# A bias row added by VectorE instead of by TensorE products, in a layer of attention and routed feed-forward

## What was changed

For the first seven of the eight tiles the pair of bias products is gone; the last of the 32 pairs of matmuls closes the sum in the bank. The bias arrives as 128 equal rows in float (512 KB instead of a row of 2 KB in another type), and VectorE multiplies it by gb once. After its two multiplications of a tile VectorE adds this to the tile, and only then counts the tile as done. For the eighth tile the pair of bias products stays as it was, from a copy of one row of the bias that VectorE makes in another place. Eight semaphores of early loads are used again for later ones, with thresholds to match (wq and hw1 become wq_hw1, ow and hw2 become ow_hw2); these renamings are left out below.

```diff
-    d("lb2", [1, D]); d("hb2", [1, D])
+    d("lb2", [1, D]); d("hb2", [128, D])
...
-    T["hb2b"] = T["h2x"].bitcast(BF16)[0:1, 0:1024]
+    T["hb2b"] = T["cvt"][0:1, :]
+    T["hb2f"] = T["h2x"]
...
     e.wait_ge(S["hh"], NCH)
-    e.dma_start(T["hb2b"], T["hb2"]).then_inc(S["hb2"], 16)
+    e.dma_start(T["hb2f"], T["hb2"]).then_inc(S["hb2"], 16)
...
+    def heavy_bias():
+        e.wait_ge(S["hb2"], 16)
+        e.wait_ge(S["l_w2"], NCH)
+        e.tensor_copy(T["hb2b"], T["hb2f"][0:1, :]).then_inc(S["hb_row"], 1)
+        e.wait_ge(S["hb_row"], 1)
+        e.tensor_tensor(T["hb2f"], T["hb2f"], T["GBb2"], ALU.mult).then_inc(S["hb_all"], 1)
+
     def heavy_out(n):
...
         e.tensor_tensor(hf[:, 0:512], pa, T["GBb2"][:, 0:512], ALU.mult)
-        e.tensor_tensor(hf[:, 512:1024], pb, T["GBb2"][:, 512:1024], ALU.mult).then_inc(S["h_ev"], 1)
+        m = e.tensor_tensor(hf[:, 512:1024], pb, T["GBb2"][:, 512:1024], ALU.mult)
+        if n == NG - 1:
+            m.then_inc(S["h_ev"], 1)
+            return
+        m.then_inc(S["hb_own"], 1)
+        e.wait_ge(S["hb_own"], n + 1)
+        e.wait_ge(S["hb_all"], 1)
+        e.tensor_tensor(hf, hf, T["hb2f"], ALU.add).then_inc(S["h_ev"], 1)
 
     for n in range(4, NG):
         stage_heavy(n)
+    heavy_bias()
     for n in range(NG):
         heavy_out(n)
...
             lhs = T["gTh"][b][:, t * 128:(t + 1) * 128]
-            e.matmul(pa, lhs, T["v_hw2b"][:, b * 1024: b * 1024 + 512], start=(b == 0), stop=False)
-            e.matmul(pb, lhs, T["v_hw2b"][:, b * 1024 + 512:(b + 1) * 1024], start=(b == 0), stop=False)
-        e.matmul(pa, T["ones1b"], T["hb2b"][:, 0:512], start=False, stop=True)
-        e.matmul(pb, T["ones1b"], T["hb2b"][:, 512:1024], start=False, stop=True).then_inc(S["h_w2"], 1)
+            last = b == 31 and n < NG - 1
+            e.matmul(pa, lhs, T["v_hw2b"][:, b * 1024: b * 1024 + 512], start=(b == 0), stop=last)
+            m = e.matmul(pb, lhs, T["v_hw2b"][:, b * 1024 + 512:(b + 1) * 1024], start=(b == 0), stop=last)
+        if n == NG - 1:
+            e.wait_ge(S["hb_row"], 1)
+            e.matmul(pa, T["ones1b"], T["hb2b"][:, 0:512], start=False, stop=True)
+            m = e.matmul(pb, T["ones1b"], T["hb2b"][:, 512:1024], start=False, stop=True)
+        m.then_inc(S["h_w2"], 1)
...
     e.wait_ge(S["l_xo"], NCH)
-    e.wait_ge(S["hb2"], 16)
     for n in range(4):
         heavy_w2(n)
...
-        "hb2": f(np.asarray(inputs["L0_ffn_heavy_b2"], np.float32)[None, :]),
+        "hb2": f(np.broadcast_to(np.asarray(inputs["L0_ffn_heavy_b2"], np.float32)[None, :], (128, D)).copy()),
```

More of the change, by code:

```diff
@@ L51 @@
 SEMS = (
[2 rows of a table removed]
+    "consts_sp", "consts_pool", "cvec", "wq_hw1_0", "wq_hw1_1", "wq_hw1_2", "wq_hw1_3",
+    "wv0", "wv1", "wv2", "wv3", "k123", "ow_hw2_0", "ow_hw2_1", "ow_hw2_2", "ow_hw2_3", "wga", "wcb", "wsb", "wgb", "rt_lg",
     "lb2", "hb2", "lw1", "lw2", "rl0", "rl1", "rl2", "rl3", "jsh", "usq",
[1 row of a table removed]
+    "goff",
     "hg0", "hg1", "hg2", "hg3", "ya0", "ya1", "ya2", "ya3", "y0", "y1", "y2", "y3",
@@ L67 @@
     "l_tp", "l_hT", "l_w1", "l_gel", "l_w2", "l_xo",
-    "h_tp", "h_hT", "h_w1", "h_gel", "h_w2", "h_ev",
+    "h_tp", "h_hT", "h_w1", "h_gel", "h_w2", "h_ev", "hb_own", "hb_row", "hb_all",
 )
@@ L281, in sp_program @@
         load_x(c)
-    e.wait_ge(S["ow1"], 16)
+    e.wait_ge(S["ow_hw2_1"], 16)
     load_x(4)
-    e.wait_ge(S["ow2"], 16)
+    e.wait_ge(S["ow_hw2_2"], 16)
     load_x(5)
-    e.wait_ge(S["ow3"], 16)
+    e.wait_ge(S["ow_hw2_3"], 16)
     for c in range(6, 11):
@@ L365, in pool_program @@
     for s8 in range(8):
-        e.dma_start(T["wq"][s8], T["wmod"][s8 * 128:(s8 + 1) * 128, 0:2048]).then_inc(S[f"wq{s8 // 2}"], 16)
+        e.dma_start(T["wq"][s8], T["wmod"][s8 * 128:(s8 + 1) * 128, 0:2048]).then_inc(S[f"wq_hw1_{s8 // 2}"], 16)
     e.dma_start(T["idb"], T["c_id"]).then_inc(S["consts_pool"], 16)
@@ L385, in pool_program @@
         e.dma_start(T["OWb"][:, k * 2048:(k + 1) * 2048].rearrange("p (s o) -> p s o", s=2),
-                    T["OW"][k * 256:(k + 1) * 256, :].rearrange("(s p) o -> p s o", p=128)).then_inc(S[f"ow{k}"], 16)
+                    T["OW"][k * 256:(k + 1) * 256, :].rearrange("(s p) o -> p s o", p=128)).then_inc(S[f"ow_hw2_{k}"], 16)
     e.wait_ge(S["modf_mm"], 1)
@@ L438, in pool_program @@
                 e.dma_start(T["v_hw1b"][:, p * 8192:(p + 1) * 8192].rearrange("p (s o) -> p s o", s=8),
-                            T["d_hw1"].rearrange("(s p) o -> p s o", p=128)[:, :, p * 1024:(p + 1) * 1024]).then_inc(S[f"hw1_{p}"], 16)
+                            T["d_hw1"].rearrange("(s p) o -> p s o", p=128)[:, :, p * 1024:(p + 1) * 1024]).then_inc(S[f"wq_hw1_{p}"], 16)
     add_row(NACC - 1)
     e.wait_ge(S["hh"], NCH)
-    e.dma_start(T["hb2b"], T["hb2"]).then_inc(S["hb2"], 16)
+    e.dma_start(T["hb2f"], T["hb2"]).then_inc(S["hb2"], 16)
     e.wait_ge(S["goff"], 1)
@@ L457, in pool_program @@
         e.dma_start(T["v_hw2b"][:, p * 8192:(p + 1) * 8192].rearrange("p (s o) -> p s o", s=8),
-                    T["hw2"][p * 1024:(p + 1) * 1024, :].rearrange("(s p) o -> p s o", p=128)).then_inc(S[f"hw2_{p}"], 16)
+                    T["hw2"][p * 1024:(p + 1) * 1024, :].rearrange("(s p) o -> p s o", p=128)).then_inc(S[f"ow_hw2_{p}"], 16)
     for n in range(4, NG):
@@ L967, in out_fold @@
             w = T["OWb"][:, s * 1024:(s + 1) * 1024]
-            e.wait_ge(S[f"ow{s // 2}"], 16)
+            e.wait_ge(S[f"ow_hw2_{s // 2}"], 16)
             e.scalar_tensor_tensor(w, w, 2.0, T["v_GAb"], ALU.mult, ALU.mult).then_inc(S["folded"], 1)
@@ L1241, in pe_program @@
         if s8 % 2 == 0:
-            e.wait_ge(S[f"wq{s8 // 2}"], 32)
+            e.wait_ge(S[f"wq_hw1_{s8 // 2}"], 32)
         for b in range(16):
@@ L1476, in heavy_w1 @@
         if j == 0 and b % 8 == 0:
-            e.wait_ge(S[f"hw1_{b // 8}"], 16)
+            e.wait_ge(S[f"wq_hw1_{b // 8}"], 48)
         for s in range(8):
@@ L1492, in heavy_w2 @@
             if n == 0 and b % 8 == 0:
-                e.wait_ge(S[f"hw2_{b // 8}"], 16)
+                e.wait_ge(S[f"ow_hw2_{b // 8}"], 32)
             lhs = T["gTh"][b][:, t * 128:(t + 1) * 128]
-            e.matmul(pa, lhs, T["v_hw2b"][:, b * 1024: b * 1024 + 512], start=(b == 0), stop=False)
-            e.matmul(pb, lhs, T["v_hw2b"][:, b * 1024 + 512:(b + 1) * 1024], start=(b == 0), stop=False)
-        e.matmul(pa, T["ones1b"], T["hb2b"][:, 0:512], start=False, stop=True)
-        e.matmul(pb, T["ones1b"], T["hb2b"][:, 512:1024], start=False, stop=True).then_inc(S["h_w2"], 1)
+            last = b == 31 and n < NG - 1
[6 more added lines that the diff above has]
+        m.then_inc(S["h_w2"], 1)
     e.wait_ge(S["h_hT"], 4)
```

## The computation

```python
def feed_forward(x, gamma, w1, b1, w2, b2):
    h = jax.nn.gelu(rms_norm(x, gamma) @ w1 + b1, approximate=False)
    return h @ w2 + b2

light_out = feed_forward(x, light_gamma, light_w1, ..., light_b2)
...
routed = jnp.take_along_axis(x, sel_idx[..., None], axis=1)      # 1024 rows
routed_out = feed_forward(routed, heavy_gamma, heavy_w1, heavy_b1, heavy_w2, heavy_b2)
heavy_out = jnp.zeros_like(x).at[batch_idx, sel_idx].set(routed_out)
return light_out + heavy_out
...
x = x + gb * ffn(h)
```

## The kernel as it stood

| what | value |
|---|---|
| time, median of 3 runs | 872.18 us (871.26 to 875.44) |
| the profiled execution: span of the slowest core | 869.7 us |
| spans of the 8 cores | 865.8 to 869.7 us |
| TensorE busy | 741.4 us (85%) |
| VectorE busy | 479.0 us (55%) |
| ScalarE busy | 439.3 us (51%) |
| share of TensorE in the chain that ended last | 63% |
| second heavy product, first half | about 686 to 744 us |
| second heavy product, second half | about 800 to 858 us |
| a VectorE operation on 128x1024 float (line 1026) | 1,279 ns |
| 512 KB issued by GpSimd (store of y), to landing | 7.3 us |
| load of the heavy bias, 2 KB, issued at 598.25 us, to landing | 6.2 us |
| first gather of heavy rows, issued at 604.25 us, to landing | 3.5 us |

### Profiler output for the unedited kernel

One profiled execution on the slowest core, in us unless ns is written; L12 is line 12 of the kernel. 1 busy time (PEld: TensorE's weight loads), 2 busy tenths in 40 slices (PEclk: granted clock), 3 DMA queues, 4 the chain that ended last, 5 costly groups with the idle time before them and its releaser, 6 DMA issues.

```text
span 869.7 us, 15410 instructions; the slowest of 8 cores (865.8 to 869.7 us)
## 1 busy us (share of the span) xinstructions
PE 741.4 (85%) x4599; PEld 371.2 (43%) x4674; DVE 479.0 (55%) x1314; ACT 439.3 (51%) x850; POOL 107.5 (12%) x164
## 2 busy tenths in 40 slices
PE   0746888989999999999687888689999999999994
PEld 0733444545555555554333333234444444444442
DVE  3337868787788779999777776874500210000010
ACT  1132256868788877776766888565033100233000
POOL 7021000001000000000112333223120001000010
PEclk9999899999999999999888999999999999999997
DMA  8999997359999994101526999988999213100113
GB/s 162 175 161 168 239 236 180 100 146 211 172 167 142 138 136 120 49 26 38 157 67 109 180 229 215 197 191 177 217 181 166 63 25 49 24 1 1 25 25 48
DMA packets 43187, 111.19 MB, mean 128 GB/s; under 512 B 5857, under 2 KB 6113, under 8 KB 43106
## 3 DMA queue, kind: packets, MB, share of 16 engines
q0 software_dynamic: 26784, 65.28, 49.0%
q1 hardware_dynamic: 16322, 44.92, 18.1%
HBM read 104.14 MB, written 52.43 MB: 180 GB/s over the span
## 4 chain that ended last, share of the span: by engine, by line
PE 63%; DVE 11%; issue 10%; ACT 7%; DMA 7%; POOL 1%; DVEq 1%; ACTq 0%; another core or an unknown queue 0%; POOLq 0%; SPq 0%
PE pX L1480 6%; PE pCR L1480 6%; PE pVA L1292 6%; PE pVB L1294 6%; PE pX L1336 5%; PE pCR L1336 5%; DMA WVb<-WV 5%; PE pVB L1496 3%; PE pCB L1496 3%; PE pCA L1495 3%; PE pVA L1495 3%; ACT ob L567 3%; PE pX L1415 2%; PE pVB L1429 1%; PE pVA L1428 1%
## 5 line engine op out<-in xcount | busy, mean ns | idle before, releaser
L1294 PE MATMUL pVB<-WVb,hT 128*128 128x512 bf16 x256 | 100.1, 391 | 0.5 <-issue 0.3
L1292 PE MATMUL pVA<-WVb,hT 128*128 128x512 bf16 x252 | 98.6, 391 | 1.7 <-DVE big L1071 1.6
L1229 DVE TENSOR_TENSOR h<-pVA,Rb 128x512 f32<-128x512 f32 x4 | 2.8, 691 | 108.6 <-PE pVB L1498 108.6
L1336 PE MATMUL pX<-OWb,ob 128*128 128x512 bf16 x256 | 60.6, 380 | 1.1 <-ACT ob L567 1.0
L1480 PE MATMUL pX<-OWb,x 128*128 128x512 bf16 x253 | 60.3, 379 | 0.2
L1336 PE MATMUL pCR<-OWb,ob 128*128 128x512 bf16 x255 | 60.3, 379 | 0.1
L1480 PE MATMUL pCR<-OWb,x 128*128 128x512 bf16 x249 | 59.8, 379 | 0.4
L708 ACT ACTIVATE WVb<-pX,hcol 128x512 bf16<-128x512 f32 x16 | 11.0, 687 | 90.1 <-PE pX L1480 90.1
L567 ACT ACTIVATE ob<-pX,bvF 128x128 bf16<-128x128 f32 x128 | 36.5, 367 | 30.7 <-PE pX L1320 30.7
L404 POOL TENSOR_SCALAR n2g<-n2c 128x1 f32<-128x1 f32 x32 | 7.1, 223 | 297.2 <-ACT big L582 203.5
L523 ACT ACTIVATE hbf<-x,nb,rs 128x1024 bf16<-128x1024 f32 x32 | 39.7, 1239 | 3.9 <-DVE nb L924 3.7
(11 more groups left out here) (352 smaller groups left out, 1806.1 us busy)
## 6 DMA issues: line engine op xcount, KB each, us to landing
x<-x_in SPq DMA_DIRECT2D x32, 512.0 KB, 12.4
y<-x SPq DMA_DIRECT2D x32, 512.0 KB, 14.5
x<-wmod POOLq DMA_DIRECT2D x24, 512.0 KB, 49.1
y<-x POOLq DMA_DIRECT2D x24, 512.0 KB, 7.3
d_hw<-hw POOLq DMA_DIRECT2D x4, 2048.0 KB, 89.9
x<-d_hw POOLq DMA_DIRECT2D x4, 2048.0 KB, 15.0
x<-hw POOLq DMA_DIRECT2D x4, 2048.0 KB, 38.8
d_h<-ob SPq DMA_DIRECT2D x20, 256.0 KB, 3.7
```

The source lines that it names most:

```text
L1292: e.matmul(T["pVA"], T["hT"][:, j * 128:(j + 1) * 128], T["WVb"][:, j * 1024: j * 1024 + 512], start=(j == 0), stop=(j == 7))
L1294: m = e.matmul(T["pVB"], T["hT"][:, j * 128:(j + 1) * 128], T["WVb"][:, j * 1024 + 512: (j + 1) * 1024], start=(j == 0), stop=(j == 7))
L1336: m = e.matmul(T[bank], T["outT"][:, j * 128:(j + 1) * 128], T["OWb"][:, j * 1024 + half * 512: j * 1024 + half * 512 + 512], start=(j == ...
```

## Measured

Run time stayed within half a per cent, down by 0.49%.

The ratio of the kernel after to the kernel before is 0.9951, with a 95% interval of 0.9936 to 0.9966: 0.49% faster. The median after is 869.63 us; that of before, over the runs beside it, is 872.72 us.

The account below looks back on a forecast made before the run. The prediction took TensorE to bound the second heavy product, with all additions beside the path. Seven tiles at 0.63 us give 4.4 us, so 872.2 - 4.4 = 867.8 us; it predicted 867.9 us, range 865.4 to 871.0 us.

Parts of the forecast that it names:

- A tile gives back 0.63 us, seven give 4.4 us.: Second heavy product on TensorE: a tile end without bias products saves 0.85 - 0.22 = 0.63 us, seven tiles 4.4 us.
- Nothing added is on the path.: VectorE's add, about 1.3 us, fits in 13.2 us idle before each tile's read; the larger bias load also stays beside the path.
- The tail behind the last tile stays.: After the eighth tile: it keeps its bias products, so the tail after them was to stay unchanged.
- The larger load lands in about 7.3 us and delays the first gather by 3 us or so, within 7.6 us of slack.: GpSimd's queue: the 512 KB bias load sits ahead of the gathers; the first gather's slack of about 7.6 us absorbs the delay.
- The strongest way to the other side, gathers pushed back 12 us and TensorE waiting 5 us,: Before the heavy tiles: larger load and later weight loads delay gathers, eating the gain, 873 us; no separate chance given.
- 867.9 us, even chances on either side of half a per cent.: Whole kernel: 867.9 us; chances 0.48 faster by over 0.5%, 0.48 within 0.5%, 0.04 slower by over 0.5%.

## Looking back

### Why the prediction was right

The main cause: apart from three waits of 0.5 to 1.0 us for VectorE and ScalarE, the same before and after, TensorE works through the heavy section and sets its length, and the pair of one-row bias products at the end of each of seven tiles held it 0.64 us. Without them the section from the first heavy product to the last bias product is 226.2 us long instead of 230.7 us, on all eight cores. With only the pairs put back into the changed kernel the section had 230.7 us again and the ratio to the kernel before was 1.0003 (0.9986 to 1.0019). With only the pairs taken out of the kernel before it had 226.2 us and the ratio was 0.9955 (0.9933 to 0.9976). The change itself measured 0.9951 (0.9936 to 0.9966).

Point by point:

- *A tile gives back 0.63 us, seven give 4.4 us.* Right: 4.48 us over seven, 0.64 us each, in both halves of the section. The price was taken as the distance of starts over a tile's end with the pair, 0.85 us, less the 0.22 us where no pair stands between; after the change the starts at the seven ends do stand 0.21 to 0.22 us apart. Adding up the durations of the two products, 0.38 and 0.37 us, would have given 0.75 us a tile and 5.3 us in all, too much: each lasts longer than the 0.22 us from one start to the next.
- *Nothing added is on the path.* Right: with only the pairs put back, the add, the load and the semaphores stay, and that kernel is not measurably slower than the kernel before. The add took 1.23 us (1.3 was estimated), and VectorE still idled at least 10.8 us before each tile behind the first.
- *The tail behind the last tile stays.* Right: 2.60 us from the last product to the issue of the last scatter in both. Leaving the pair on the last tile matters: with the add on that tile too, TensorE ended 0.53 us earlier and the last scatter was issued 0.87 us later.
- *The larger load lands in about 7.3 us and delays the first gather by 3 us or so, within 7.6 us of slack.* The conclusion held; the size of the load was low. It landed in 9.8 us on the profiled core; over all cores and kernels with this load whose traces show its landing it took 7.2 to 10.5 us, and what makes the difference is not shown. The gather took 5.5 us instead of 3.5, and 5.6 us of slack were left. That the larger load did this is not shown either: with the small load kept and only the pairs taken out, the gather took 4.6 to 5.2 us on the cores that show it.
- *The strongest way to the other side, gathers pushed back 12 us and TensorE waiting 5 us,* did not come about: no wait of TensorE for a DMA in the heavy section showed on any core. Yet a slack had been worked out for the first gather alone. The second four, issued behind the weight loads, had less room. In the profiled executions the tightest on the profiled cores landed about 3.1 us before TensorE read it (643.14 + 36.9 us, read at 683.16) before the change, and 1.6 us (643.12 + 38.8 us, read at 683.55) after. That the larger load took this margin is not shown: in the two other kernels with the same load, one with the pairs put back and one with the add on all eight tiles, this gather took 34.7 to 36.5 us on the cores that show it, inside the 34.1 to 36.9 us before the change. That the margin of these four sufficed was not worked out beforehand, and so was in part luck.
- *867.9 us, even chances on either side of half a per cent.* The ratio of 0.9951 is a gain of 0.49%, on that border, and its interval reaches to both sides of it, so the measurement doesn't settle the side either. From 872.72 us, 0.9951 gives 868.4 us.

Why a pair costs 0.64 us and not 0.43: with the bias product made 128 rows deep, no faster product but one of the same shape as its neighbours, the distance over a tile's end fell from 0.85 to 0.64 us and the section from 230.7 to 229.1 us. In the kernel before, the second product of the first pair is the row that splits the 0.85 us:

```profile
700.51 0.37 PE L1498 MATMUL pVB<-h2x,ones1b 1*128 1x512 bf16 x1
```

From the last full product to the pair, starting at 700.28 us, it is 0.31 us, within the pair 0.23 us, and from the pair to the next tile 0.31 us again. At the eight tiles of that kernel the starts stood 0.30 to 0.32 us apart where one-row and 128-row products met, and 0.22 to 0.23 us within a pair.

The Trainium skill, "TensorEngine Tiling (Array Packing)", section "Key Properties", says that a change of tiling mode, as opposed to a change of tile, drains TensorE. The trace shows about 0.1 us more at each change between 128-row and one-row products; that such a change is a change of tiling mode, and that a drain fills the 0.1 us, can't be seen in it.

The Trainium skill, "TensorE: Matmul & The Clock Gate", section "Why this matters for your kernels", says that a single matmul of 32 rows takes as long as one of 128. The trace agrees for one row: the second product of a pair starts 0.23 us after the first, against 0.22 us between full ones, and both kinds last 0.37 to 0.38 us.

### What to carry to other kernels

Price the removal of a matmul by the distance between starts across the place, with it and without it, and look for the row "without" elsewhere in the same trace; here a product of one row cost as much as a full one, and the two changes of shape around a pair 0.2 us more. Work moved to an idle engine was free for all tiles but the last, whose evacuation is the end of the kernel, so a mixed scheme can beat either pure one: here the add on the last tile too brought the end 0.7 us later, counted from the start of the section. Where the times of whole runs scatter by as much as the effect, measure the length of the section from its own first to its own last instruction: here it repeated to 0.02 us on every core.

### What the runs showed of the hardware that was not expected

The indirect gathers of the second half, issued by GpSimd at about 642 us and later, just behind a weight load of 2 MB, took 36 to 39 us to land on the profiled cores before and after the change. Those of the first half, issued ahead of these loads, took 3.5 to 6.9 us. The tightest of the second half were ready only 3.1 us (before) and 1.6 us (after) before TensorE read them. That the loads ahead of them are what holds them back is not shown by a run of its own.
